# First experts of a two-layer decoder: GpSimd's addition of a pass waits also for ScalarE's first evacuation four passes later

## The chip, the cores and the metric

The kernel runs on the 8 cores of one Trainium2 chip. The batch of 128 sequences is cut into 16 sequences for each core, and the cores exchange nothing. The metric is the device time in microseconds of the slowest core.

## The reference

Two decoder layers on `x` of shape (128, 64, 128), float32. Each layer adds an attention, a second mixing step and a mixture of experts, each behind a layer norm. The change lies in the first layer's experts:

```python
xt = x.reshape(-1, D)                                   # D = 128
scores = softmax(xt @ gate_w.T)                         # 8 experts
idx = top_k(scores + gate_b, 2)[1]
cw = sum(one_hot(idx) * scores_at_idx)                  # weight of each expert for each row
h1 = einsum('td,efd->etf', xt, w1) + b1                 # 2 x 128 columns
h3 = einsum('td,efd->etf', xt, w3) + b3
a = swiglu(h1 * h3)                                     # clamped, silu
y = einsum('etf,edf->etd', a, w2) + b2
out = einsum('te,etd->td', cw, y) + shared_expert(xt)
x = x + out
```

All 8 experts and the shared one are computed for every row; the weight `cw` is zero where an expert was not picked.

## The kernel before, in words

A core holds 1,024 rows of 128 numbers. The first layer's experts work on halves of 512 rows: 9 experts (the shared one is the first) times 2 halves are 18 **passes**, m = 0 to 17. No tensor of a pass leaves the chip. Each engine runs a list of its own, written by `at_ticks`: for each tick, the stages that are due at it run in the order in which they are listed; the engines meet only at semaphores.

What one pass does, engine by engine (lines of the profile):

- TensorE, `hidden_products(m)`: four blocks of three matmuls each (L43, L44, L45: high and low parts of the float32 operands), into PSUM banks 0 to 3. The first two blocks wait until banks 0 and 1 are free, that is for `product_ready` of the first half of pass m - 1; the other two for its second half. Then, in the same tick, `outputs(m - 3)` (L639): the down projection of an earlier pass.
- ScalarE, `body(m)`: two evacuations of PSUM with a bias into `first` (L1007), each of which counts `first_ready` up by one; then the Silu of the pass before (`gate`, L1015); then `weigh(m - 3)` (L1029, or L1026 where one scale serves all rows): the down projection times the expert's weight, into `weighed`, a ring of 5 buffers in SBUF.
- VectorE, `products(m)`: two multiplications of a PSUM bank with `first` (L841, one operand in PSUM, one in SBUF), two clamps from SBUF to SBUF (L845, L847), and `multiply(m - 1)` (L857, both operands in SBUF). In some ticks the routing of the second half of the rows comes behind that: `route_pick` (L808 to L814: small instructions on 128x32 tiles) behind pass 7, and `route_mix` (L821 to L831) behind pass 8.
- GpSimd, `add(m)` in the tick of pass m + 4: `x = weighed + x` on a 128x512 tile (L429), both operands in SBUF. It waits for `weighed_ready` and for its own earlier addition (`added`). There are 16 calls (m = 0 to 15) and 18 additions, since a call with the last but one expert adds the experts' biases too. The last two additions are VectorE's. Behind the calls of two ticks stands `next_invert`, the small steps of the next layer norm (L152 to L158), whose result ScalarE waits for.

`apart` is a semaphore increment that stands between two waits. `ADD_LATER` is 4 and `EX` is 9. `add` is called by one stage of GpSimd's list, `(BODY + ADD_LATER, 2 * EX - LAST, add)`.

Of the kernel before, what the change touches and what calls it, by code (L numbers as in the profile page):

```python
# [27 lines left out]
def wait(eng, sem, value):  # L28

    if value > 0:  # L30
        eng.wait_ge(sem, value)  # L31


def apart(eng, sem):

    eng.sem_inc(sem, 1)
# [153 lines left out]
def first_layer(nc, io, kept, early):  # L190
# [4 lines left out]
    with phase(nc, "one") as (sb, ps, sem, sems, open_block):  # L195
        HP, W = H // 2, HD + 1
        E, EX, Y, R, RING, UP_RING = 8, 9, 10, 3, 5, 6
# [93 lines left out]
        up_high_ready, up_low_ready, h_done, first_ready, product_ready, gate_clamped, linear_clamped, gated_ready, hidden_ready, expert_done, weighed_ready, added = sems(  # L291
                "up_high_ready", "up_low_ready", "h_done", "first_ready", "product_ready", "gate_clamped", "linear_clamped",
                "gated_ready", "hidden_ready", "expert_done", "weighed_ready", "added")
# [4 lines left out]
        apart_pool, apart_dve, idle_set = sems("apart_pool", "apart_dve", "idle_set")  # L298
# [7 lines left out]
        BODY, LATER, ADD_LATER = 11, 3, 4  # L306
# [20 lines left out]
        def output_of(m):  # L327

            s, ei = divmod(m, EX)
            return s * Y + ei + (ei >= BIASED)  # L330

        def outputs_with(m):
            return [output_of(m)] + ([output_of(m) + 1] if m % EX == BIASED - 1 else [])
# [40 lines left out]
        def _(pool):  # L374
# [46 lines left out]
                    .then_inc(front_low, 1)  # L421

            def add(m):
                for n in outputs_with(m):
                    pool.wait_ge(weighed_ready, n + 1)
                    apart(pool, apart_pool)
                    wait(pool, added, n)
                    rows = x[:, (n // Y) * JT:(n // Y + 1) * JT, :]
                    pool.tensor_tensor(rows, weighed[:, n % RING], rows, ALU.add).then_inc(added, 1)  # L429
# [16 lines left out]
            def combine(k):  # L446
# [3 lines left out]
                for n, step_of in enumerate(COMBINED[k]):  # L450
                    if at + n:
# [5 lines left out]
                     (2, 1, lambda _: spread_keys(1)), (0, NT, shift),  # L457
                     (4, NT, lambda i: cross_invert(pool, i)), *late(7, lambda i: i == JT - 1 or part_rows(i)),
                     *each((3, 6), bias_rows), (BODY + ADD_LATER, 2 * EX - LAST, add), (NEXT, 2, lambda k: next_invert(pool, k)),
                     (COMBINE, len(COMBINED), combine))  # L460
            pool.wait_ge(next_in, 16)
# [1673 lines left out]
```

## Time and profile before

| | |
|---|---|
| time, median of 3 runs | 389.9 us (388.98 to 390.89) |
| the profiled execution | 392.02 us, span of its slowest core 390.2 us |
| spans of the 8 cores | 383.3 to 390.2 us |
| TensorE busy (matmuls) | 344.2 us, 88% of the span |
| VectorE busy | 273.0 us, 70% |
| ScalarE busy | 219.5 us, 56% |
| GpSimd busy | 166.6 us, 43% |
| the 18 additions of L429 | 25.3 us busy, 1,406 ns each |

The span is the time from a core's first instruction to its last. The 18 passes lie between 80 and 165 us of it. An engine's busy time is an average over stages; what an instruction of the passes is worth is read from its stage: from the start of one pass on TensorE to the start of the next, and from what TensorE waited for in between. In a timeline, "x2" behind a row means that two instructions of one form stand in it, one behind the other.

### The profile page before, as it was taken

The numbers are of one execution on the slowest core, as the hardware profiler recorded it, in microseconds if no ns is written. First come the engines' busy times: TensorE is split into PE (matmuls) and PEld (weight loads), VectorE is DVE, ScalarE is ACT, GpSimd is POOL, SyncE is SP. The second block draws the span as 40 slices with busy tenths as digits, with TensorE's granted clock in tenths as the row PEclk, the third lists the DMA queues.
The fourth block names the chain that finished last, engine by engine and source line by source line (L and its number), as shares of the span: only waits on it lengthen the run. The fifth ranks groups of instructions, "written<-read, shape, count | busy, mean of one in ns | idle before, by whom it ended". The sixth has DMA issues, their size and how long they took to land. (4 is left out here: it accounts for less than half of the span.)

```text
span 390.2 us, 9426 instructions; the slowest of 8 cores (383.3 to 390.2 us)
## 1 busy us (share of the span) xinstructions
PE 344.2 (88%) x3627; PEld 270.2 (69%) x3627; DVE 273.0 (70%) x598; ACT 219.5 (56%) x415; POOL 166.6 (43%) x236
## 2 busy tenths in 40 slices
PE   2787979987998999958889988799999999999994
PEld 0344657775886788635677876776777788988884
DVE  4687895659979987548998348959853368565554
ACT  3967655347887679744566854426666454222220
POOL 4439798332633445427955434728932220000000
PEclk9996995899999999998999999899999999999999
DMA  7600000410000000039000003000302010000000
GB/s 183 227 2 1 3 2 2 141 37 3 0 3 0 1 2 1 3 100 279 7 2 3 2 2 111 3 0 4 109 2 55 0 55 1 3 0 29 0 2 28
DMA packets 4670, 13.70 MB, mean 35 GB/s; under 512 B 1289, under 2 KB 1426, under 8 KB 4370
## 3 DMA queue, kind: packets, MB, share of 16 engines
q1 hardware_dynamic: 4626, 13.10, 11.0%
q8 instruction: 29, 0.48, 0.5%
q14 instruction: 15, 0.12, 0.1%
HBM read 12.57 MB, written 0.52 MB: 34 GB/s over the span
## 5 line engine op out<-in xcount | busy, mean ns | idle before, releaser
L1970 ACT ACTIVATE kept_qT<-two_bank 128x512 f32<-128x512 f32 x32 | 19.0, 597 | 45.5 <-PE two_bank L45 45.4
L1803 DVE TENSOR_TENSOR kept_qT<-two_bank,kept_qT 128x512 f32<-128x512 f32 x32 | 21.8, 690 | 21.9 <-PE two_bank L45 19.8
L429 POOL TENSOR_TENSOR kept_x<-one_key_memory,kept_x 128x512 f32<-128x512 f32 x18 | 25.3, 1406 | 26.6 <-ACT one_key_memory L1029 24.5
L43 PE MATMUL one_bank<-kept_xnT_high,one_up_high 128*128 128x512 f32 x72 | 29.7, 412 | 5.5 <-DVE one_key_memory L841 5.3
L841 DVE SCALAR_TENSOR_TENSOR one_key_memory<-one_bank,one_up_b,one_key_memory 128x512 f32<-128x512 f32 x36 | 26.0, 746 | 8.8 <-ACT one_key_memory L1007 8.4
L1628 PEld LDWEIGHTS two_bank<-two_key_memory,kept_qT 128*128 128x128 f32 x256 | 30.6, 192 | 1.4 <-issue 0.3
L1628 PE MATMUL two_bank<-two_key_memory,kept_qT 128*128 128x128 f32 x256 | 31.2, 275 | 0.2 <-DVE kept_x L1816 0.2
L1007 ACT ACTIVATE one_key_memory<-one_bank,one_up_b 128x512 f32<-128x512 f32 x36 | 24.4, 693 | 12.0 <-PE one_bank L45 9.1
L45 PE MATMUL one_bank<-kept_xnT_high,one_up_low 128*128 128x512 f32 x72 | 28.2, 392 | 0.0
L44 PE MATMUL one_bank<-kept_xnT_low,one_up_high 128*128 128x512 f32 x72 | 28.1, 391 | 0.0
L43 PE MATMUL two_bank<-kept_xnT_high,two_up_high 128*128 128x512 f32 x64 | 26.6, 415 | 0.0
L45 PE MATMUL two_bank<-kept_xnT_high,two_up_low 128*128 128x512 f32 x64 | 25.2, 393 | 0.0
L44 PE MATMUL two_bank<-kept_xnT_low,two_up_high 128*128 128x512 f32 x64 | 25.0, 391 | 0.0
L1029 ACT ACTIVATE one_key_memory<-one_bank,one_cw 128x128 f32<-128x128 f32 x64 | 18.2, 375 | 5.8 <-PE one_bank L639 5.6
L1306 POOL TENSOR_TENSOR two_scored<-two_scored,two_top 128x1024 f32<-128x1024 f32 x8 | 15.2, 1903 | 11.8 <-DVE two_top L1673 11.6
L43 PEld LDWEIGHTS one_bank<-kept_xnT_high,one_up_high 128*128 128x128 f32 x72 | 13.5, 188 | 9.2 <-issue 6.8
L639 PEld LDWEIGHTS one_bank<-one_down_memory,one_key_memory 128*128 128x128 f32 x144 | 18.0, 191 | 2.5 <-issue 0.8
L400 POOL TENSOR_TENSOR early_scored<-early_scored,one_top 128x1024 f32<-128x1024 f32 x8 | 15.3, 1916 | 10.2 <-DVE one_top L754 10.0
L1338 POOL TENSOR_TENSOR two_e<-two_e,two_inv 128x1024 f32<-128x1024 f32 x8 | 15.2, 1905 | 10.3 <-DVE two_inv L1743 10.3
L519 PE MATMUL one_bank<-kept_idle 128*128 128x512 f32 x56 | 19.4, 477 | 0.0
L1331 POOL TENSOR_TENSOR two_scored<-two_scored,two_top 128x1024 f32<-128x1024 f32 x8 | 15.2, 1905 | 9.4 <-DVE two_top L1736 9.2
L1816 DVE SCALAR_TENSOR_TENSOR kept_x<-two_bank,two_cw,kept_x 128x128 f32<-128x128 f32 x64 | 17.9, 342 | 1.9 <-PE two_bank L1628 1.6
(327 smaller groups left out, 939.8 us busy)
## 6 DMA issues: line engine op xcount, KB each, us to landing
one_up<-in_up SPq DMA_DIRECT2D x3, 768.0 KB, 8.7
two_ao_memory<-in_up SPq DMA_DIRECT2D x4, 512.0 KB, 4.8
two_wout<-in_xout SPq DMA_DIRECT2D x1, 1024.0 KB, 12.5
two_key_memory<-in_down SPq DMA_DIRECT2D x1, 1024.0 KB, 5.9
kept_latent_w<-in_latent_w SPq DMA_DIRECT2D x1, 576.0 KB, 8.3
one_down_memory<-in_down SPq DMA_DIRECT2D x1, 576.0 KB, 5.2
kept_x<-in_x SPq DMA_DIRECT2D x2, 256.0 KB, 5.8
one_r_memory<-in_ctxT SPq DMA_DIRECT2D x1, 512.0 KB, 8.5
```

Of the source, the lines that this page charges most:

```text
L43: pe.matmul(out, w_high, m_high, start=True, stop=False)
L44: pe.matmul(out, w_high, m_low, start=False, stop=False)
L45: return pe.matmul(out, w_low, m_high, start=False, stop=True)
L429: pool.tensor_tensor(rows, weighed[:, n % RING], rows, ALU.add).then_inc(added, 1)
L519: pe.matmul(bank[:, into, :], kept.idle[:, :], kept.idle[:, None, :].broadcast_to([P, 4, P]), start=True, stop=True)
L639: last = pe.matmul(bank[:, EXPERT_BANK + n % 2, at], hidden[:, m % R, at], down[:, y, :], start=True, stop=True)
L841: dve.scalar_tensor_tensor(out=prod[:, m % R, hf, :], in0=bank[:, H_BANK + 2 * hf + 1, :], scalar=up_b[:, ei, 2 * hf + 1:2 * hf + 2], in1= ...
L1007: act.activation(first[:, m % R, hf, :], bank[:, H_BANK + 2 * hf, :], ACT.Identity, bias=up_b[:, ei, 2 * hf:2 * hf + 1]).then_inc(first_re ...
L1029: last = act.activation(weighed[:, n % RING, j, :], product[:, j, :], ACT.Copy, scale=cw[:, s * JT + j, y:y + 1])
L1628: last = pe.matmul(bank[:, EXPERT_BANK + m % 2, at], hidden[:, m % RING, c, at], down[:, m % E, c, :], start=(c == 0), stop=(c == 1))
L1803: dve.tensor_tensor(hidden[:, m % RING, hf, :], bank[:, H_BANK + 2 * hf + 1, :], first[:, m % RING, hf, :], ALU.mult)\
L1970: act.activation(first[:, m % RING, hf, :], bank[:, H_BANK + 2 * hf, :], ACT.Silu).then_inc(first_ready, 1)
```

## The change

`add(m)` waits first until ScalarE has written the first of the two evacuations of pass m + 4, where there is such a pass (m = 0 to 13); then it goes on as before. No computing instruction is added, removed or put in another order: 14 waits and 14 semaphore increments are added on GpSimd.

```diff
             def add(m):
+
+                if m + ADD_LATER < 2 * EX:
+                    pool.wait_ge(first_ready, 2 * (m + ADD_LATER) + 1)
+                    apart(pool, apart_pool)
                 for n in outputs_with(m):
                     pool.wait_ge(weighed_ready, n + 1)
                     apart(pool, apart_pool)
```

GpSimd's list with its waits, from the first addition to the end of the first layer; before (L152 to L158 are the steps of the next layer norm, of which two of four are shown):

```order
L429 TENSOR_TENSOR kept_x<-one_key_memory,kept_x 128x512 [waits one_weighed_ready]
L429 TENSOR_TENSOR kept_x<-one_key_memory,kept_x 128x512 [waits one_weighed_ready,one_added] x10
L152 TENSOR_SCALAR one_nln_spread<-one_nln_moments 128x2 [waits one_nln_moments_done]
L153 TENSOR_TENSOR one_nln_rstd<-one_nln_spread,one_nln_power 128x2 [waits one_nln_inverting]
...
L429 TENSOR_TENSOR kept_x<-one_key_memory,kept_x 128x512 [waits one_weighed_ready,one_added]
```

and with the change, where the line of the addition is L433:

```order
L433 TENSOR_TENSOR kept_x<-one_key_memory,kept_x 128x512 [waits one_first_ready,one_weighed_ready]
L433 TENSOR_TENSOR kept_x<-one_key_memory,kept_x 128x512 [waits one_first_ready,one_weighed_ready,one_added] x6
L433 TENSOR_TENSOR kept_x<-one_key_memory,kept_x 128x512 [waits one_weighed_ready,one_added]
L433 TENSOR_TENSOR kept_x<-one_key_memory,kept_x 128x512 [waits one_first_ready,one_weighed_ready,one_added] x3
L152 TENSOR_SCALAR one_nln_spread<-one_nln_moments 128x2 [waits one_nln_moments_done]
L153 TENSOR_TENSOR one_nln_rstd<-one_nln_spread,one_nln_power 128x2 [waits one_nln_inverting]
...
L433 TENSOR_TENSOR kept_x<-one_key_memory,kept_x 128x512 [waits one_first_ready,one_weighed_ready,one_added]
```

The order is the same; `one_first_ready` is new among the waits. The row without it is the second addition of a call that makes two.

## Rows read from the trace of the kernel before

**Rows 1.** Stretch us: busy (count) of PE, PEld, DVE, ACT, POOL; PEclk, DMA, GB/s

```profile
99.00:171.00 72.00, 67.41 (x402) 54.29 (x404) 57.94 (x112) 55.78 (x134) 30.19 (x32) 1.00 0.00 1
```

**Rows 2.** The same view: TensorE's passes 8 to 12, from start to start

```profile
115.61:121.18 5.57, 3.90 (x21) 3.23 (x21) 4.84 (x14) 5.32 (x13) 1.33 (x2) 1.00 0.02 3
121.18:126.09 4.91, 4.91 (x28) 4.16 (x29) 4.74 (x14) 2.87 (x7) 1.22 (x1) 1.00 0.00 0
126.09:130.70 4.61, 3.89 (x21) 3.25 (x21) 4.61 (x6) 3.28 (x8) 2.83 (x2) 1.00 0.00 0
130.70:134.40 3.70, 3.70 (x21) 3.21 (x21) 3.70 (x6) 2.36 (x5) 1.36 (x1) 1.00 0.01 2
134.40:138.05 3.65, 3.65 (x23) 3.15 (x21) 3.09 (x6) 2.93 (x7) 1.40 (x1) 1.00 0.00 0
```

**Rows 3.** Timeline of TensorE, first matmuls of passes 9 and 11: start, us, ... [idle <-releaser]

```profile
121.18 0.47 PE L43 MATMUL one_bank<-kept_xnT_high,one_up_high 128*128 128x512 f32 x1 [1.67 <-DVE one_key_memory L841]
130.70 0.47 PE L43 MATMUL one_bank<-kept_xnT_high,one_up_high 128*128 128x512 f32 x1 [0.72 <-DVE one_key_memory L841]
```

**Rows 4.** Timeline of VectorE, passes 8 to 10 with routing between

```profile
118.50 1.23 DVE L811 TENSOR_TENSOR one_biased<-one_score,one_gate_b 128x32 f32<-128x32 f32 x1
119.87 0.37 DVE L814 MAX8 one_best<-one_biased 128x8 f32<-128x8 f32 x4
120.28 1.41 DVE L841 SCALAR_TENSOR_TENSOR one_key_memory<-one_bank,one_up_b,one_key_memory 128x512 f32<-128x512 f32 x2
121.61 1.09 DVE L845 TENSOR_SCALAR one_key_memory<-one_key_memory 128x512 f32<-128x512 f32 x1
...
122.95 0.68 DVE L857 SCALAR_TENSOR_TENSOR one_key_memory<-one_key_memory 128x512 f32<-128x512 f32 x1
123.55 0.18 DVE L821 TENSOR_TENSOR one_above<-one_biased,one_best 128x32 f32<-128x32 f32 x1
...
125.02 1.41 DVE L841 SCALAR_TENSOR_TENSOR one_key_memory<-one_bank,one_up_b,one_key_memory 128x512 f32<-128x512 f32 x2
126.68 1.52 DVE L847 TENSOR_SCALAR one_key_memory<-one_key_memory 128x512 f32<-128x512 f32 x1
128.12 1.77 DVE L857 SCALAR_TENSOR_TENSOR one_key_memory<-one_key_memory 128x512 f32<-128x512 f32 x1
129.82 1.40 DVE L841 SCALAR_TENSOR_TENSOR one_key_memory<-one_bank,one_up_b,one_key_memory 128x512 f32<-128x512 f32 x2
```

**Rows 5.** Timeline of GpSimd: the additions of passes 4, 5 and 6 (two)

```profile
118.41 1.27 POOL L429 TENSOR_TENSOR kept_x<-one_key_memory,kept_x 128x512 f32<-128x512 f32 x1 [2.85 <-ACT one_key_memory L1029]
121.12 1.29 POOL L429 TENSOR_TENSOR kept_x<-one_key_memory,kept_x 128x512 f32<-128x512 f32 x1 [1.44 <-ACT one_key_memory L1029]
126.44 2.91 POOL L429 TENSOR_TENSOR kept_x<-one_key_memory,kept_x 128x512 f32<-128x512 f32 x2 [4.03 <-ACT one_key_memory L1029]
```

**Rows 6.** Instructions of the experts' tile: duration ns min/median/max, first and last start

```profile
L841 DVE SCALAR_TENSOR_TENSOR one_key_memory<-one_bank,one_up_b,one_key_memory x36: 735/750/753, 81.8 to 157.0; 128x512 f32<-128x512 f32 x36
L429 POOL TENSOR_TENSOR kept_x<-one_key_memory,kept_x x18: 1267/1320/1737, 104.1 to 163.7; 128x512 f32<-128x512 f32 x18
```

**Rows 7.** Timeline of ScalarE: weighing of pass 4, evacuations of passes 8 and 9

```profile
117.11 1.13 ACT L1029 ACTIVATE one_key_memory<-one_bank,one_cw 128x128 f32<-128x128 f32 x4
118.11 1.28 ACT L1007 ACTIVATE one_key_memory<-one_bank,one_up_b 128x512 f32<-128x512 f32 x2
...
122.20 0.69 ACT L1007 ACTIVATE one_key_memory<-one_bank,one_up_b 128x512 f32<-128x512 f32 x1 [1.26 <-issue]
```

**Rows 8.** Timeline of GpSimd and VectorE in pass 13

```profile
139.10 1.57 POOL L429 TENSOR_TENSOR kept_x<-one_key_memory,kept_x 128x512 f32<-128x512 f32 x1 [1.77 <-ACT one_key_memory L1026]
139.79 0.75 DVE L841 SCALAR_TENSOR_TENSOR one_key_memory<-one_bank,one_up_b,one_key_memory 128x512 f32<-128x512 f32 x1 [0.28 <-ACT one_key_memory L1007]
...
141.80 0.42 DVE L845 TENSOR_SCALAR one_key_memory<-one_key_memory 128x512 f32<-128x512 f32 x1
```

**Rows 9.** Timeline of GpSimd: the first step of the next layer norm

```profile
144.14 0.19 POOL L152 TENSOR_SCALAR one_nln_spread<-one_nln_moments 128x2 f32<-128x2 f32 x1 [3.46 <-DVE one_nln_moments L143]
```

## The prediction, made blind

> **What bounds the kernel in the stage of the change.** I read the stretches first. From 99 to 171 us, nearly all of the first layer's passes, TensorE is busy for 67.41 of 72 us at a granted clock of 1.00, that is 2.4 GHz [rows 1]: the passes are TensorE's, and a gain must come out of its idle time. So I cut them from the start of one pass to the start of the next [rows 2]. An undisturbed pass takes 3.65 or 3.70 us with TensorE busy throughout, and 4.91 us where two outputs stand behind it (pass 9). Two passes stick out: pass 8 takes 5.57 us with 3.90 busy, and pass 10 takes 4.61 with 3.89 busy. The timeline of TensorE names what ended the idle time: pass 9 began 1.67 us late and pass 11 0.72 us late, each time released by VectorE's first multiplication L841 of the pass before [rows 3]. These 2.39 us are all that TensorE waits for VectorE here, and so the most that any relief of VectorE can give.
>
> Why is VectorE late there? In its timeline one instruction after another takes longer than its twins: L811 takes 1.23 us on a small tile, clamp L845 1.09 against 0.42, clamp L847 1.52, and L857 1.77 against 0.68 [rows 4]. Each began inside an addition of GpSimd and ended shortly behind it: L811 at 119.73 behind the addition of pass 4 (118.41 + 1.27 = 119.68), L847 at 128.20 and L857 at 129.89 behind the two of pass 6, which ran from 126.44 to 129.35 [rows 4, 5]. L841, which has one operand in PSUM and one in SBUF, is never drawn out: 735 to 753 ns in all 36 [rows 6], though one of them ran wholly inside an addition [rows 8]. So an addition beside the multiplications is free and one beside the clamps, L857 or the routing is not. The change ties the addition to ScalarE's first evacuation, behind which VectorE's two L841 come.
>
> **The change, addition by addition.** I put "F" for the first evacuation of a pass. An addition begins 0.17 us after what releases it (weighing ended at 117.11 + 1.13 = 118.24, addition at 118.41) [rows 5, 7]. F lasts 0.69 and begins 1.02 us after its pass on TensorE (121.18 to 122.20) [rows 3, 7].
>
> Pass 4's addition. F of pass 8 ends at 118.11 + 0.69 = 118.80, so the addition begins at 118.97 instead of 118.41. L811, which begins at 118.50, is then alone; its neighbours on such tiles take some 0.19, as L821 with 0.18 does [rows 4], so it ends 1.04 us earlier. Behind it stand four MAX8, 0.37 us together, at 118.83 to 119.20: the addition now begins beside them, which the trace before shows nowhere. Bounds: nothing, as for L841, or held to the addition's end at about 120.25, which eats the whole 1.04. I take nothing: MAX8 reads one SBUF tile, as L841 does, and neither of the drawn-out kinds fits it. Then L841 begins at 119.24 instead of 120.28, and pass 9 at 119.24 + 0.75 + 0.15 = 120.14 instead of 121.18: 1.04 us gained. (0.75 is one L841 [rows 6], 0.15 the step from its end to the matmul, 121.03 to 121.18.)
>
> Pass 5's addition. F of pass 9 ends at 120.14 + 1.02 + 0.69 = 121.85, so the addition runs from 122.02 to 123.3 or later. On VectorE the clamp L845 comes 1.33 behind L841 (120.28 to 121.61), at 120.57, and now takes 0.42: its 0.67 of delay is gone. L857 follows two clamp steps of 0.34 later at 121.24, and the mix of the routing 0.60 behind that at 121.84 [rows 4]. Undisturbed, the mix lasts 123.55 to 125.02, that is 1.47 us, and the next L841 would begin at 123.31. But the addition now falls into the mix, which has instructions of the drawn-out kind. Bounds: nothing, or one whole addition, 1.27 us; nearest is L811, an instruction of that kind and size, which lost 1.04 when it began 0.09 into an addition. I take 1.2: one instruction loses nearly a whole addition and the rest run free. L841 begins at 124.5 instead of 125.02, and pass 10 at 124.5 + 0.75 + 0.15 = 125.4. TensorE alone would be there at 120.14 + 4.91 = 125.05. So 0.35 us are lost again, and 0.7 of the gain is left against 126.09.
>
> Pass 6's two additions. F of pass 10 ends at 125.4 + 1.71 = 127.1; they run from 127.3 to about 130. In the kernel before they took L847 and L857, 1.10 and 1.08 us [rows 4, 5]. Now both clamps (from 125.8) and L857 are over by 127.2, and L841 of pass 10 follows F at once and ends at 127.9. TensorE wants pass 11 at 125.4 + 3.70 = 129.1 and no longer waits: 129.1 against 130.70, **1.6 us gained**. The second addition may still hold the next clamp for up to 0.8 us; that hides under TensorE's pass, since the L841 behind it has to be over only at 132.6.
>
> The other additions. For passes 2, 3, 7, 8, 9 and 13 the wait shifts the addition to the multiplications; TensorE waits for none of them now, so they give nothing. For passes 0, 1 and 10 to 12 GpSimd is so late already that F is over when it comes to the wait. A wait and an increment more take a fraction of the 0.17 us on an engine with 1.4 to 4.0 us idle before each addition [rows 5]. Behind the waiting addition stands the next layer norm's inversion: GpSimd waited 3.46 us for VectorE before it [rows 9], and pass 9's addition, moved to F of pass 13, ends before that wait is over. ScalarE's ring of five `weighed` buffers needs an addition only four outputs later, more than two passes.
>
> **Sum.** 1.04 - 0.35 + 0.91 = 1.6 us on the way to pass 11, and from there TensorE runs at its own pace as before. What comes behind starts when the first layer ends, so the gain is carried to the end. The profiled execution would go from 392.02 to 390.4 us; it lies 2.1 us above the median of the three runs, and from that median, 389.9, I get **388.3 us**. Those three runs spread by 1 us to each side; a measurement can tell some 0.5% (1.95 us) from no change, so the forecast lies inside that bound.
>
> The Trainium skill bears on both choices above: "SBUF — State Buffer", section "Who interferes with whom", says that a VectorE instruction with two SBUF inputs, or one that uses both ports for one tensor, contends with a GpSimd instruction that reads SBUF, and that the one that begins first keeps the other out entirely. By that rule MAX8, with one input, runs free, and the two-input instructions of the mix are held by pass 5's addition: 1.6 us, as in the sum, while the wait alone, taken as moving the additions out of harm, would give 2.0. The rows agree with it for L811, L857 and L841; no run here shows MAX8 or the mix beside an addition yet.
>
> **Rivals.**
> 1. The mix escapes (the addition comes too late for it, or its instructions are not held): pass 10 begins at 125.05, pass 11 at 128.75, 1.95 us gained, 387.9 us. For it speaks only that no row shows the mix beside an addition; against it, that L811 is of its kind. Chance 0.15.
> 2. MAX8 is held, so pass 9 begins as late as before. The clamp's 0.67 is still saved, but the addition then meets the mix from 123.06 and takes 1.2 again; pass 10 begins 0.3 late at 126.4, pass 11 at 130.1 instead of 130.70: 0.6 us gained, 389.3 us. Chance 0.15.
> 3. The wait does not do what it says: the addition still begins ahead of L811 (F of pass 8 ends only 0.3 us after L811's start), or TensorE's idle time only changes its releaser, for instance to ScalarE, whose stretch in pass 8 is 5.32 of 5.57 us busy [rows 2]. Then nothing: 389.9 us. Chance 0.08.
> 4. Slower: an addition tied to F reaches into the clamps in every pass. Back to back, the clamp comes 1.33 us behind L841's start and the addition ends 0.17 + 1.27 to 1.74 behind F [rows 6], so an overlap of 0.1 to 0.6 us is possible. It decides from the point where it is more than VectorE has spare: 3.65 - 3.09 = 0.56 us in pass 12 [rows 2]. If each of nine moved calls held a clamp for a whole addition, 9 x (1.28 - 0.56) = 6.5 us less the 1.6 gained: 4.9 us slower, 394.8. Against it: the addition at 139.10 sits beside L841, just as the change wants it, and the clamp behind it takes 0.42 [rows 8]. Chance 0.04.
>
> The forecast has 0.58. The range, 386.8 to 389.8, takes in the first two rivals with the spread of the runs about them and leaves out most of the third and all of the fourth. Faster by over 0.5% needs 1.95 us: half of the first rival and, by the spread, somewhat under a half of the forecast, 0.36 together. Slower by over 0.5% is the fourth, 0.04. The rest, 0.60, is within.
>
> **What would show it.** In the changed profile L811 takes about 0.19 us, L845 of pass 8 and L847 of passes 9 and 10 some 0.42, L857 0.68; one instruction of the mix takes over 1 us. Passes 8, 9 and 10 take about 4.5, 5.3 and 3.7 us. TensorE no longer idles 1.67 and 0.72 us. I am wrong if L814 or L841 is drawn out, if pass 8 still takes over 5 us, if passes past 11 grow, or if the stretch from pass 11 to the end takes back what was won.

## The result: a little faster, by the forecast mechanism

Over 17 runs of each kernel the ratio of the changed kernel to the one before is 0.9939, with a 95% interval of 0.9912 to 0.9967. The medians of all 17 are 389.66 and 391.21 us; the ratio leaves out the few runs in which the four cores of one die ran at a lower clock or the time was otherwise over 1.5% above the fastest. By the ratio the change gives about 2.4 us (1.3 to 3.4). The forecast was 1.6 us, a ratio of 0.9959: inside the interval. The point estimate, 0.6%, lies just beyond the bound of 0.5% within which the forecast had put it; the interval has both sides of that bound. The forecast time, 388.3 us, started from a median of three runs, 389.9, where all 17 have 391.21; so the 389.66 measured lies only 0.14 us below the top of the forecast's range, and the ratio is the better comparison.

The span of the changed kernel's profile, 390.3 us, is no shorter than that of before: its slowest core (core 3) began pass 4 at 100.41 us, where that of before (core 0) began it at 99.27, and took 0.8 us longer behind pass 17. When pass 4 begins differs that much between the cores of one execution: 92.83 to 99.27 us before, 92.68 to 100.41 with the change. So the stage is compared, from TensorE's start of pass 4 to its start of pass 17. The busy time by stretch, before and with the change (columns: stretch, its length, busy time of PE, PEld, DVE, ACT and POOL with their counts, TensorE's clock, share of DMA, GB/s); of before pass 15 and the whole stage, whose passes 8 to 12 are [rows 2]:

```profile
145.78:149.74 3.96, 3.89 (x23) 3.23 (x22) 3.82 (x10) 3.61 (x10) 1.68 (x3) 1.00 0.00 0
99.27:153.83 54.56, 52.00 (x292) 44.31 (x291) 48.40 (x96) 43.96 (x100) 24.45 (x25) 1.00 0.00 1
```

With the change, passes 8 to 12 and 15 of core 3, and the stage:

```profile
116.75:121.28 4.53, 3.87 (x20) 3.23 (x21) 3.87 (x14) 4.52 (x11) 1.68 (x2) 1.00 0.00 0
121.28:126.37 5.09, 4.98 (x28) 4.19 (x29) 4.92 (x14) 3.85 (x12) 1.51 (x2) 1.00 0.00 0
126.37:130.03 3.66, 3.66 (x21) 3.15 (x21) 3.06 (x6) 2.42 (x4) 1.60 (x2) 1.00 0.00 0
130.03:133.67 3.64, 3.64 (x23) 3.15 (x22) 3.42 (x6) 2.94 (x7) 2.26 (x2) 1.00 0.01 2
133.67:137.32 3.65, 3.65 (x24) 3.15 (x22) 2.77 (x6) 2.94 (x7) 1.28 (x1) 1.00 0.02 4
145.05:149.06 4.01, 3.89 (x23) 3.23 (x22) 3.87 (x10) 3.66 (x10) 1.72 (x3) 1.00 0.00 0
100.41:153.13 52.72, 51.73 (x293) 44.19 (x291) 45.47 (x95) 43.86 (x100) 23.45 (x25) 1.00 0.00 1
```

The stage takes 52.72 instead of 54.56 us. This is the same on all eight cores: 52.70 to 52.76 us, before 54.50 to 54.58, read from the first matmuls in each core's timeline. The gain lies in pass 8 (5.57 to 4.53) and pass 10 (4.61 to 3.66), and pass 9 gives a little back (4.91 to 5.09). VectorE is busy for 2.9 us less at the same work, and the clock is 1.00, 2.4 GHz, throughout. Behind the stage nothing is won or lost: from the start of pass 17 to the end of the span the cores took 235.7 us on average before (234.4 to 236.4) and 235.9 with the change (235.0 to 237.2).

TensorE's waits for others from 100 to 170 us (total, times, longest), where two waits of 1.67 and 0.72 us stood before [rows 3]:

```profile
PE one_bank L43 <- DVE one_key_memory L845: 0.7, 1, 0.7
```

The timeline of VectorE with the change (core 3; its lines are 4 higher than before, so L815 was L811, L818 was L814, L845 was L841, and the clamps are L849 and L851). It answers to [rows 4]:

```profile
119.64 0.19 DVE L815 TENSOR_TENSOR one_biased<-one_score,one_gate_b 128x32 f32<-128x32 f32 x1
119.98 0.37 DVE L818 MAX8 one_best<-one_biased 128x8 f32<-128x8 f32 x4
120.39 1.41 DVE L845 SCALAR_TENSOR_TENSOR one_key_memory<-one_bank,one_up_b,one_key_memory 128x512 f32<-128x512 f32 x2
121.71 0.42 DVE L849 TENSOR_SCALAR one_key_memory<-one_key_memory 128x512 f32<-128x512 f32 x1
...
122.98 0.19 DVE L825 TENSOR_TENSOR one_above<-one_biased,one_best 128x32 f32<-128x32 f32 x1
...
123.30 0.19 DVE L827 TENSOR_REDUCE one_above_n<-one_above 128x4 f32<-128x32 f32 x1
123.41 1.24 DVE L828 TENSOR_TENSOR_SCAN one_rank<-one_not_first,one_level 128x32 f32<-128x32 f32 x1
...
125.47 1.41 DVE L845 SCALAR_TENSOR_TENSOR one_key_memory<-one_bank,one_up_b,one_key_memory 128x512 f32<-128x512 f32 x2
...
127.13 0.42 DVE L851 TENSOR_SCALAR one_key_memory<-one_key_memory 128x512 f32<-128x512 f32 x1
127.47 0.69 DVE L861 SCALAR_TENSOR_TENSOR one_key_memory<-one_key_memory 128x512 f32<-128x512 f32 x1
...
130.14 1.16 DVE L849 TENSOR_SCALAR one_key_memory<-one_key_memory 128x512 f32<-128x512 f32 x1
```

And GpSimd's, which answers to [rows 5]:

```profile
120.23 1.27 POOL L433 TENSOR_TENSOR kept_x<-one_key_memory,kept_x 128x512 f32<-128x512 f32 x1 [2.85 <-ACT one_key_memory L1011]
123.27 1.29 POOL L433 TENSOR_TENSOR kept_x<-one_key_memory,kept_x 128x512 f32<-128x512 f32 x1 [1.77 <-ACT one_key_memory L1011]
128.35 2.66 POOL L433 TENSOR_TENSOR kept_x<-one_key_memory,kept_x 128x512 f32<-128x512 f32 x2 [3.79 <-ACT one_key_memory L1011]
```

The releaser is now L1011, the evacuation, where it was L1029, the weighing. The first addition begins when L815 is over and ends before the clamps. The second falls into the mix of the routing: L828, which takes 0.21 us when nothing is beside it (experiment 7), begins 0.14 us into the addition and ends at 124.65, 0.09 us behind it. The third and fourth leave L851 and L861 of their pass alone, and the fourth draws out a clamp of the next pass, L849 at 130.14; the pass after that begins on time all the same (3.64 us).

### The profile page after: what moved, and what is told of

Its sections match the earlier page's. It is cut to its first block and busy times, and to the rows that moved or that the text cites. A ratio compares the mean times of both kernels' runs of the same rounds, so it can differ in the third digit from the quotient of the medians.

```text
span 390.3 us, 9440 instructions; the slowest of 8 cores (380.4 to 390.3 us)
## 1 busy us (share of the span) xinstructions
PE 344.0 (88%) x3627; PEld 270.3 (69%) x3627; DVE 270.3 (69%) x598; ACT 219.5 (56%) x415; POOL 165.2 (42%) x236
## 5 line engine op out<-in xcount | busy, mean ns | idle before, releaser
L433 POOL TENSOR_TENSOR kept_x<-one_key_memory,kept_x 128x512 f32<-128x512 f32 x18 | 24.3, 1350 | 26.4 <-ACT one_key_memory L1011 22.9
L845 DVE SCALAR_TENSOR_TENSOR one_key_memory<-one_bank,one_up_b,one_key_memory 128x512 f32<-128x512 f32 x36 | 26.2, 748 | 9.9 <-ACT one_key_memory L1011 9.5
L1011 ACT ACTIVATE one_key_memory<-one_bank,one_up_b 128x512 f32<-128x512 f32 x36 | 24.4, 695 | 10.2 <-PE one_bank L45 8.9
L643 PE MATMUL one_bank<-one_down_memory,one_key_memory 128*128 128x128 f32 x144 | 19.0, 277 | 0.0
```

The lines of the kernel that those rows point to most:

```text
L643: last = pe.matmul(bank[:, EXPERT_BANK + n % 2, at], hidden[:, m % R, at], down[:, y, :], start=True, stop=True)
L845: dve.scalar_tensor_tensor(out=prod[:, m % R, hf, :], in0=bank[:, H_BANK + 2 * hf + 1, :], scalar=up_b[:, ei, 2 * hf + 1:2 * hf + 2], in1= ...
L1011: act.activation(first[:, m % R, hf, :], bank[:, H_BANK + 2 * hf, :], ACT.Identity, bias=up_b[:, ei, 2 * hf:2 * hf + 1]).then_inc(first_re ...
```

## The experiments

Each expectation was on record before its run. The measure is the stage from pass 4 to pass 17, which repeats within about 0.1 us from core to core; ratios of whole times stand beside it. Edits are against the changed kernel, but for experiment 6, which edits the kernel before.

### 1. The wait in the calls of passes 4, 5 and 6 alone

```diff
-                if m + ADD_LATER < 2 * EX:
+                if m in (4, 5, 6):
```

> The new wait stands only in the calls of passes 4, 5 and 6 (four additions). Measured by the stretch from TensorE's start of pass 4 to its start of pass 17, 54.5 us in the kernel before and 52.7 with the change. Theory (the gain comes from L811, L845, L847 and L857 between passes 8 and 10, which no longer meet an addition): the whole gain stays, 52.7 us, pass 8 takes 4.5, pass 9 5.1, pass 10 3.65; in all about 1.8 us less than before. Rival (each moved call gives its share): four of ten additions, some 53.8 us, and in all about 0.7 us less.

Passes 8, 9 and 10, and the stage (core 6):

```profile
114.17:118.69 4.52, 3.87 (x20) 3.22 (x21) 3.79 (x14) 4.51 (x11) 1.05 (x1) 1.00 0.02 4
118.69:123.77 5.08, 4.99 (x29) 4.19 (x29) 4.91 (x14) 3.84 (x12) 1.52 (x2) 1.00 0.00 0
123.77:127.40 3.63, 3.63 (x21) 3.14 (x21) 3.05 (x6) 2.44 (x5) 1.57 (x2) 1.00 0.00 0
97.82:150.48 52.66, 51.73 (x293) 44.19 (x291) 45.40 (x96) 43.86 (x100) 24.55 (x25) 1.00 0.00 1
```

The whole gain of the stage is there; the ratio is 0.9960 (0.9935 to 0.9985). The theory holds and the rival falls.

### 2. The wait in all other calls

```diff
-                if m + ADD_LATER < 2 * EX:
+                if m + ADD_LATER < 2 * EX and m not in (4, 5, 6):
```

> The new wait stands in all calls but those of passes 4, 5 and 6. Theory: nothing is gained, 54.5 us from pass 4 to pass 17, passes 8 to 10 at 5.6, 4.9 and 4.6 us, the whole time within 0.3 us of before. Rival (each moved call gives its share): some 53.4 us, and about 1.1 us less in all.

Passes 8 and 10, pass 15, and the stage (core 1):

```profile
113.25:118.82 5.57, 3.90 (x20) 3.22 (x21) 4.91 (x14) 5.32 (x13) 1.96 (x3) 1.00 0.00 0
...
123.70:128.33 4.63, 3.90 (x22) 3.26 (x21) 4.63 (x6) 3.30 (x8) 2.85 (x2) 1.00 0.00 0
143.34:147.50 4.16, 3.89 (x24) 3.24 (x22) 4.01 (x10) 3.81 (x10) 2.01 (x3) 1.00 0.01 2
96.89:151.56 54.67, 51.90 (x293) 44.27 (x291) 47.71 (x95) 43.96 (x100) 23.97 (x25) 1.00 0.00 1
```

Nothing is gained, and pass 15 loses 0.2 us (4.16 against 3.96 before). The ratio is 1.0008 (0.9985 to 1.0031). The two experiments part the change cleanly: four of its additions carry all of it.

### 3. The second evacuation instead of the first

```diff
-                    pool.wait_ge(first_ready, 2 * (m + ADD_LATER) + 1)
+                    pool.wait_ge(first_ready, 2 * (m + ADD_LATER) + 2)
```

> The additions wait for the second evacuation of pass m + 4 instead of the first, so they begin some 1.2 us later, beside the second multiplication, and reach about 0.7 us into the first clamp. Theory: VectorE loses up to 0.75 us in a pass, less than it has spare, since it waits for both evacuations of every pass and so does not fall further behind; TensorE does not notice. The addition of pass 5 then comes behind the mix of the routing, so pass 9 takes 4.9 instead of 5.1 us: 52.5 to 52.8 us from pass 4 to pass 17. Rival (any overlap with the clamps costs TensorE): passes grow by 0.2 us or more, over 54 us.

The two additions of pass 6 meet both clamps of pass 10 (VectorE, core 0):

```profile
127.43 1.12 DVE L849 TENSOR_SCALAR one_key_memory<-one_key_memory 128x512 f32<-128x512 f32 x1
128.47 1.52 DVE L851 TENSOR_SCALAR one_key_memory<-one_key_memory 128x512 f32<-128x512 f32 x1
```

and pass 9, pass 11 and the stage take

```profile
118.79:123.67 4.88, 4.88 (x29) 4.16 (x29) 4.71 (x15) 3.56 (x10) 1.96 (x2) 1.00 0.00 0
...
127.32:131.40 4.08, 3.89 (x23) 3.23 (x22) 4.08 (x6) 3.09 (x8) 3.08 (x3) 1.00 0.01 2
97.78:150.54 52.76, 51.70 (x292) 44.24 (x291) 48.28 (x95) 43.85 (x100) 22.85 (x25) 1.00 0.00 1
```

The stage came out as expected, its parts only in part. Pass 9 escapes the mix (4.88), as expected. But the pair of additions holds VectorE for 0.70 + 1.10 = 1.8 us in one pass, and there TensorE does wait: pass 11 takes 4.08 instead of 3.65. Even one overlap is not quite free where the routing stands behind it: with a clamp of 1.06 us pass 8 takes 4.64 instead of 4.53. Pass 15 takes 3.70 instead of 4.01, since the clamps of pass 14 meet no addition here, and makes up for much of this. So that TensorE does not notice held clamps, as the theory had it, is not borne out, and the sum came out right in part by luck. The ratio is 0.9945 (0.9923 to 0.9967).

### 4. Behind VectorE's multiplications

```diff
-                    pool.wait_ge(first_ready, 2 * (m + ADD_LATER) + 1)
+                    pool.wait_ge(product_ready, 2 * (m + ADD_LATER) + 2)
```

> The additions wait for as much as in the change, but for the second multiplication L841 of pass m + 4 on VectorE, behind which the clamps stand, instead of ScalarE's first evacuation. Theory (the place beside VectorE's instructions decides): in most passes a clamp or L857 takes 1.2 to 1.8 us; VectorE then has some 3.8 us of work in a pass of 3.65, so passes grow to 3.7 to 3.9 us and the stretch from pass 4 to pass 17 takes 53.3 to 55 us, up to all of the gain lost. Rival (holding GpSimd's additions back is what helps, wherever they go): 52.7 us as with the change.

VectorE and GpSimd in pass 12, from one L845 to the next (core 3):

```profile
131.52 1.40 DVE L845 SCALAR_TENSOR_TENSOR one_key_memory<-one_bank,one_up_b,one_key_memory 128x512 f32<-128x512 f32 x2
132.84 0.41 DVE L849 TENSOR_SCALAR one_key_memory<-one_key_memory 128x512 f32<-128x512 f32 x1
133.17 0.42 DVE L851 TENSOR_SCALAR one_key_memory<-one_key_memory 128x512 f32<-128x512 f32 x1
133.51 1.78 DVE L861 SCALAR_TENSOR_TENSOR one_key_memory<-one_key_memory 128x512 f32<-128x512 f32 x1
135.21 1.40 DVE L845 SCALAR_TENSOR_TENSOR one_key_memory<-one_bank,one_up_b,one_key_memory 128x512 f32<-128x512 f32 x2
```

```profile
133.19 1.55 POOL L433 TENSOR_TENSOR kept_x<-one_key_memory,kept_x 128x512 f32<-128x512 f32 x1 [0.45 <-DVE one_key_memory L845]
```

Pass 8, pass 11 and the stage:

```profile
114.77:119.86 5.09, 3.87 (x22) 3.22 (x21) 4.37 (x14) 5.08 (x13) 1.54 (x1) 1.00 0.01 3
...
128.72:132.40 3.68, 3.68 (x22) 3.17 (x22) 3.68 (x6) 2.93 (x7) 2.82 (x2) 1.00 0.01 2
...
98.41:151.98 53.57, 51.94 (x292) 44.37 (x291) 51.13 (x95) 43.84 (x100) 25.54 (x24) 1.00 0.00 1
```

The additions are held back more than in the change, and nearly half of the stage's gain is gone: the place decides, not the holding back. L861 takes 1.78 us in nearly every pass (1.26 in pass 8). In passes 10 to 12 VectorE has no pause left (3.68 of 3.68 us busy in pass 11) and sets a pass of 3.69 us from one L845 to the next. The ratio is 1.0012 (0.9975 to 1.0048), no gain that can be told.

### 5. A wait that is met long before

```diff
-                    pool.wait_ge(first_ready, 2 * (m + ADD_LATER) + 1)
+                    pool.wait_ge(first_ready, 1)
```

> The same wait and increment in the same 14 calls, but for the very first evacuation, which is over long before. Theory: the wait costs and gives nothing by itself, 54.5 us from pass 4 to pass 17 and the whole time within 0.3 us of before. Rival (the added instructions on GpSimd shift it enough by themselves): some of the 1.8 us is gained.

The stage (core 2):

```profile
97.22:151.80 54.58, 51.94 (x293) 44.29 (x291) 48.42 (x95) 43.96 (x100) 24.46 (x25) 1.00 0.00 1
```

Wait and increment by themselves do nothing: 54.58 us, ratio 1.0014 (0.9982 to 1.0047).

### 6. Additions of 8 columns

```diff
-                    pool.tensor_tensor(rows, weighed[:, n % RING], rows, ALU.add).then_inc(added, 1)
+                    pool.tensor_tensor(rows[:, 0, 0:8], weighed[:, n % RING, 0, 0:8], rows[:, 0, 0:8], ALU.add).then_inc(added, 1)
```

> The kernel before, with GpSimd's 18 additions cut to 8 of their 512 columns; the rest of these additions is left out, so this is the bound of what moving them can give. Theory: passes 8, 9 and 10 take 4.5, 4.9 and 3.65 us, pass 15 some 3.7 instead of 4.0: about 52.2 us from pass 4 to pass 17, of which the change has taken 1.8 of 2.3 us. Rival (the change has already taken all that there is): 52.7 us. Second rival (GpSimd's additions hold VectorE in places that TensorE feels all along): under 51.5 us.

Pass 9, pass 15 and the stage (core 5):

```profile
118.28:123.17 4.89, 4.88 (x28) 4.16 (x28) 4.72 (x16) 3.67 (x11) 0.27 (x1) 1.00 0.00 0
...
141.85:145.54 3.69, 3.69 (x23) 3.20 (x22) 3.00 (x10) 3.41 (x9) 1.13 (x4) 1.00 0.00 0
97.39:149.63 52.24, 51.48 (x293) 44.16 (x291) 42.06 (x96) 43.68 (x100) 8.37 (x25) 1.00 0.00 1
```

So the additions cost the stage 2.3 us before, and the change takes 1.8 of them. What is left is 0.2 us in pass 9 and 0.3 in pass 15. The ratio is 0.9934 (0.9911 to 0.9958).

### 7. Pass 5's addition behind the mix of the routing

```diff
-                if m + ADD_LATER < 2 * EX:
+                if m == 5:
+                    pool.wait_ge(cw_ready, 2)
+                    apart(pool, apart_pool)
+                elif m + ADD_LATER < 2 * EX:
```

> The change, but the addition of pass 5 waits for the end of the mix of the routing instead of the first evacuation of pass 9. Theory: no instruction of the mix is held (the scan takes 0.2 instead of 1.24 us), TensorE is then the bound of pass 9, which takes 4.9 instead of 5.1 us: 52.5 us from pass 4 to pass 17. Rival (the addition meets other instructions behind the mix, and these cost as much): 52.7 us or more.

The scan (core 7; its lines are 3 higher than with the change) and the clamp L852, which the addition now meets:

```profile
121.09 0.21 DVE L831 TENSOR_TENSOR_SCAN one_rank<-one_not_first,one_level 128x32 f32<-128x32 f32 x1
...
123.47 0.57 DVE L852 TENSOR_SCALAR one_key_memory<-one_key_memory 128x512 f32<-128x512 f32 x1
```

The scan takes 0.21 us, the clamp behind loses only 0.15, pass 9 takes 4.89 us and the stage 52.56: as the theory had it. The ratio is 0.9945 (0.9925 to 0.9965).

### 8. And pass 10's addition behind the clamps of pass 14

```diff
+                elif m == 10:
+                    pool.wait_ge(linear_clamped, m + ADD_LATER + 1)
+                    apart(pool, apart_pool)
                 elif m + ADD_LATER < 2 * EX:
```

(in addition to the edit of experiment 7)

> As the one before, and the addition of pass 10, which still draws clamp L849 of pass 14 out to 1.37 us, waits for the clamps of pass 14 instead. Theory: that clamp takes 0.42, VectorE is 0.9 us earlier at pass 15, whose period falls from 4.0 to about 3.7: 52.2 us from pass 4 to pass 17. Rival (the next layer norm's inversion, which stands behind this addition on GpSimd, is then late and ScalarE waits for it): pass 15 or 16 grows, 52.5 us or more.

Pass 15 and the stage (core 6):

```profile
145.12:148.81 3.69, 3.69 (x23) 3.19 (x22) 3.00 (x10) 3.41 (x9) 2.38 (x3) 1.00 0.00 0
100.66:152.88 52.22, 51.47 (x293) 44.15 (x291) 44.77 (x95) 43.68 (x100) 23.11 (x25) 1.00 0.00 1
```

The rival, that the layer norm's inversion comes late, falls: pass 16 takes 4.07 us as with the change. With every addition done in full, the stage now stands where it stood with the additions all but taken away. The ratio is 0.9945 (0.9920 to 0.9970): half a microsecond in 390 is less than these comparisons tell, so that this version beats the change is shown for the stage and not for the whole time.

### 9. MAX8 inside an addition

```diff
-                if m + ADD_LATER < 2 * EX:
+                if m == 4:
+                    pool.wait_ge(route, ROUTE + 5)
+                    apart(pool, apart_pool)
+                elif m + ADD_LATER < 2 * EX:
```

> The change, but the addition of pass 4 waits for L814's multiplication of the routing (the line ahead of L815, which was L811) instead of the first evacuation of pass 8. It then begins about when L815 ends, so that the four MAX8 begin inside it, and it ends at least 0.5 us before the clamps of pass 8. Theory (an instruction with one input in SBUF is not held by an addition): the MAX8 take 0.37 us together as before, pass 8 takes 4.5 us, 52.7 us from pass 4 to pass 17. Rival (the second of the prediction: they are held until the addition ends): 1.2 us or more for the MAX8, pass 8 takes 5.3 to 5.6 us, 53.3 to 53.8 us.

With the change the addition began only 0.12 us before the four MAX8 were over, which tells little. Here (core 6, lines 3 higher) they begin inside it:

```profile
118.06 0.37 DVE L821 MAX8 one_best<-one_biased 128x8 f32<-128x8 f32 x4
```

```profile
117.97 1.27 POOL L436 TENSOR_TENSOR kept_x<-one_key_memory,kept_x 128x512 f32<-128x512 f32 x1 [2.51 <-DVE one_biased L818]
```

They take 0.37 us as ever, the addition its 1.27, pass 8 takes 4.53 us and the stage 52.69. The rival falls. The ratio is 0.9922 (0.9902 to 0.9942), although the stage is the change's to 0.05 us; its interval, from three runs of this kernel, leaves out the 0.9954 that the stage's gain alone would give. The scatter between kernels of the same stage is about what separates the 2.4 us of the result from the 1.8 of the stage.

## Why the prediction was right, step by step

- **The bound.** TensorE bounds the stage, and additions of 8 columns win 2.3 us in it. The prediction's 2.39 us, as the most that any relief of VectorE can give, comes near that by luck. Of the 1.67 us ahead of pass 9, 0.7 stay with additions of 8 columns too. And the listed waits leave out some of what TensorE lost: pass 10 became 0.95 us shorter, not 0.72, and the start of pass 16 hung on VectorE as well, with no wait listed. There pass 10's addition held a clamp of pass 14, the next L841 came late, and some 0.75 + 0.15 us behind its start pass 16 began, at 149.74; without that hold pass 15 takes 3.69 instead of 3.96 us (experiments 6 and 8). VectorE before:

```profile
145.89 1.32 DVE L845 TENSOR_SCALAR one_key_memory<-one_key_memory 128x512 f32<-128x512 f32 x1
...
148.85 1.40 DVE L841 SCALAR_TENSOR_TENSOR one_key_memory<-one_bank,one_up_b,one_key_memory 128x512 f32<-128x512 f32 x2
```

- **Pass 4's addition.** Pass 8 was to take 120.14 - 115.61 = 4.53 us and took 4.53. The open point, whether MAX8 is held, was decided by its one input in SBUF; experiment 9 shows the decision to be right, and takes away the second rival.
- **Pass 5's addition.** The step that the plain reading of the change leaves out, that this addition lands in the mix, came as forecast, on the scan L828. The hold was put at 1.2 us and was 1.24 - 0.21 = 1.03. So VectorE's next L841 came 4.19 us behind the start of pass 9 and not 4.36, and pass 9 took 5.09 instead of 5.26 us. This is the mis-sized term: most of the 0.2 us by which the stage gained more (1.8) than forecast (1.6). The rows of before could have bounded it more closely. L811 and L845 each lost what was left of the addition when they began, less 0.13 to 0.14 us: 119.68 - 118.50 = 1.18, lost 1.04, and 122.41 - 121.61 = 0.80, lost 0.67. By this estimate one addition of 1.27 us costs no more than about 1.13; the scan, with 1.15 us of the addition left, lost 1.03. The first rival, that the mix escapes, did not happen; experiment 7 made it happen, and it gave the stage 0.2 us more.
- **Pass 6's additions.** Both clamps and L857 of their pass were over before them; the second addition drew out the next clamp, 1.16 against 0.42, within the 0.8 us allowed for, and TensorE did not notice. Pass 10 took 3.66 us, not the 3.70 of the sum.
- **The other additions.** Experiments 1 and 2 show that they give nothing (moving them costs 0.05 us in pass 15, 4.01 against 3.96 in experiment 1). The step from the release to the addition was put at 0.17 us; with the new wait it was 0.29 (evacuation over at 119.25 + 0.69 = 119.94, addition at 120.23) and 0.27 us in the next pass. Nothing hung on it.
- **The third rival** (the wait does nothing) did not come about: the first addition began 0.40 us behind the end of L815 (119.83 to 120.23), and of TensorE's waits for VectorE one of 0.7 us is left.
- **The fourth rival** (slower) had its mechanism right and its price far too high. Experiment 4 puts the additions where they draw out L861 in nearly every pass: VectorE then needs 3.69 us in a pass against TensorE's 3.65, so a hold of 1.1 us in a pass costs TensorE 0.04, where the rival's reckoning gives 1.1 - 0.56 = 0.54. Its spare time of 0.56 us was too small: the row of pass 12 that it came from [rows 2] had caught VectorE making up for the holds before it. With the change the same pass has VectorE busy for 2.77 us and not 3.09, and by experiment 4 a pass without the hold needs 3.69 - 1.10 = 2.59 us. The loss that experiment 4 does show lies mostly in pass 8, 5.09 against 4.53 us, where a held L861 and the routing stand ahead of the multiplication.
- **The whole time.** The gain of the stage, 1.8 of 391.2 us, would be a ratio of 0.9954, inside the measured interval. That the point estimate says 0.6 us more is not explained by anything in the profiles, and the ratios of experiments 1, 7, 8 and 9, whose stages differ by half a microsecond in all, lie from 0.9922 to 0.9960.

The Trainium skill's rule ("SBUF — State Buffer", section "Who interferes with whom": a VectorE instruction with two SBUF inputs, or one that uses both ports for one tensor, contends with a GpSimd instruction that reads SBUF, and the one that comes first keeps the other out) is borne out by the runs on both sides. Held to the end of an addition were the clamps (1.52 against 0.42), L857 (1.78 against 0.68), L811 (1.23 against 0.19) and the scan (1.24 against 0.21). That a clamp is held is measured; which of the rule's two kinds it belongs to, no run shows. Not held were MAX8, the TENSOR_REDUCE at 123.30, which began 0.03 us into an addition and took 0.19, and the multiplication with one operand in PSUM.

## What to carry to other kernels

When two engines hold each other up, look for the longest stretch in which the other one's instructions are of a kind that is not held, and tie the work that has time to spare to the event that opens that stretch; a wait can so make a kernel faster. The event has to be checked against each place, since one rule for all passes is right for the regular ones and wrong where other work stands in between (here the mix of the routing). Count only what the bounding engine waited for: in the kernel before, VectorE's clamps, L857, L811 and one more (L774, 1.78 against 0.69 us) took some 8 us more than their usual durations between 97 and 170 us on core 0, and by experiment 6 TensorE had felt 2.3 of them in the stage.

## What the runs showed of the hardware that had not been expected

The sum of the prediction had no term for an addition that is held itself. One that comes while a clamp runs waits too: in experiment 4 it begins at 133.19, 0.02 us behind the start of a clamp of 0.42 us, and takes 1.55 us where it takes 1.27 beside MAX8 and the multiplications (experiment 9). Which instruction pays is a matter of tenths of a microsecond: in experiment 3 both additions of a pair caught a clamp, at 127.43 and 128.47, and cost TensorE 0.4 us, while with the change the pair caught one clamp and cost nothing.
